# Query projection of heads 2 to 15 by seven block products for a pair of heads, in an eight-core attention and feed-forward layer

## The edit

Heads 0 and 1 stay as they were. The other 14 go in seven pairs. The product of a pair (2048 x 256 weights, 1024 tokens) is cut into 2 by 2 blocks, the sum of 2048 into halves, the 256 columns into the two heads, the tokens into the two chunks, and is worked out with seven products of 8 matmuls in place of eight. GpSimd makes five sums of weight blocks for each pair and four of token blocks once, each in four operations (the fourth, a difference, overwrites the block that it is taken from); VectorE makes a fifth, also in place and in four operations. All seven products of a pair go through bank 7 one after the other: two are copied out by ScalarE (`keep_product`), five are taken off by VectorE in eight operations on 128x512 float32 (`query_drain`). Output weights of heads 2, 3 and 8 to 11 are loaded after the last product, and the projection takes the heads in another order. Two groups of semaphores of the last stage are merged into one each.

```diff
-QBLOCKS = {9: (0, 0, 1, 2), 10: (0, 1, 3, 2), 11: (0, 3, 7, 2), 0: (0, 7, 10, 1), 1: (0, 10, 16, 1),
-           3: (1, 0, 4, 1), 4: (1, 4, 6, 1), 5: (1, 6, 11, 1), 6: (1, 11, 13, 1), 7: (1, 13, 16, 1)}
+NPAIR = 7
+QORDER = (2, 5, 1, 3, 4, 7, 6)
+
+
+LATE = (2, 3, 8, 9, 10, 11)
+PROJECTED = tuple(h for h in range(HEADS) if h not in LATE) + LATE
+
+
+PAIR_UNITS = {2: ((0, 4), (1, 4)), 5: ((3, 4), (5, 4)), 1: ((6, 5), (7, 3)), 3: ((9, 3), (10, 5)), 4: ((12, 4), (13, 4)), 7: ((16, 4), (18, 4)), 6: ((20, 1), (21, 2), (22, 5))}
+
+
+def query_work():
+
+    work = {0: [("direct", 2, 0, 10)], 1: [("direct", 2, 10, 16)], 4: [("direct", 3, 0, 5)],
+            5: [("direct", 3, 5, 10)], 6: [("direct", 3, 10, 16)]}
+    for p in range(1, NPAIR + 1):
+        for k in QORDER:
+            units = PAIR_UNITS[k]
+            if p == 1:
+                units = {2: ((2, 8),), 5: ((8, 8),), 1: ((10, 4), (11, 4)), 3: ((12, 5), (13, 2), (14, 1)), 4: ((16, 4), (17, 4)), 7: ((19, 4), (20, 4)), 6: ((22, 2), (23, 6))}[k]
+            elif p == NPAIR and k == 6:
+                units = ((24, 8),)
+            n = 0
+            for u, m in units:
+                work.setdefault(24 * (p - 1) + u, []).append((p, k, n, n + m))
+                n += m
+            assert n == 8
+    return work
+
+
+QWORK = query_work()
+QDRAINS = {}
+for _p in range(1, NPAIR + 1):
+    for _k in (1, 3, 4, 7, 6):
+        _u = ({1: 12, 3: 15, 4: 18, 7: 21, 6: 24} if _p == 1 else
+              {1: 8, 3: 11, 4: 15, 7: 19, 6: 23})[_k]
+        if _p == NPAIR and _k == 6:
+            _u = 27
+        QDRAINS.setdefault(24 * (_p - 1) + _u, []).append((_k, _p))
+QKEEPS = {}
+for _p in range(1, NPAIR + 1):
+    QKEEPS[24 * (_p - 1) + 2] = (0, _p)
+    QKEEPS[24 * (_p - 1) + (9 if _p == 1 else 6)] = (1, _p)
...
-    wq = [at(f"a_wq{i}", 152 + X + 4 * i, [128, MCN * 128], BF16) for i in range(3)]
+    wq = [at(f"a_wq{i}", 152 + X + 4 * i, [128, MCN * 128], BF16) for i in range(2)]
+    wp = [at(f"a_wp{i}", (16, 32)[i], [128, 7168], BF16) for i in range(2)]
+    xq1 = at("a_xq1", 190 + X, [128, 8 * 512], BF16)
+    xq6 = at("a_xq6", 8, [128, 8 * 512], BF16)
+    xq7 = [at(f"a_xq7{i}", (198 + X, 214)[i], [128, 4 * 512], BF16) for i in range(2)]
+    qa0 = at("a_qa0", 206, [128, 512], F32)
+    qb = at("a_qb", 208, [128, 512], F32)
+    qc = at("a_qc", 210, [128, 512], F32)
+    qt = at("a_qt", 212, [128, 512], F32)
...
+    def qa(p):
+
+        return qa0 if p % 2 else qraw[1]
+
+    def query_rows(n):
+
+        if n < 4:
+            return qraw[n % 2].ap()
+        return (qb, qc, qraw[0], qa(n // 4))[n % 4].ap()
+
+    def query_ready(eng, n):
+
+        if n < 4:
+            eng.wait_ge(qcp_done, n + 1)
+        else:
+            eng.wait_ge(qres_done, 4 * (n // 4 - 1) + (1, 3, 4, 2)[n % 4])
+
+    def query_used(eng, n):
+
+        if n >= 0:
+            eng.wait_ge(qr_step, 4 * n + 3)
+            eng.wait_ge(sqq_done, n + 1)
...
+        def load_pair(p):
+
+            for i in range(2):
+                q.dma_start(wp[p % 2].ap()[:, i * 2048:(i + 1) * 2048],
+                            dwq[2 * p + i]).then_inc(wp_in[p % 2], 16)
+
+        def pair_sums(p, first, last):
+
+            w = wp[p % 2].ap()
+            q.wait_ge(wp_in[p % 2], 32 * ((p + 1) // 2))
+            for i, (dst, one, two, op) in enumerate((
+                    (5120, 2048, 3072, ALU.add), (4096, 0, 1024, ALU.add),
+                    (6144, 0, 3072, ALU.add), (1024, 1024, 3072, ALU.subtract),
+                    (2048, 2048, 0, ALU.subtract))[first:last], first):
+                if i >= 3:
+                    q.wait_ge(wp_done, 5 * (p - 1) + 3)
+                q.tensor_tensor(w[:, dst:dst + 1024], w[:, one:one + 1024], w[:, two:two + 1024],
+                                op).then_inc(wp_done, 1)
+
+        def x_pair(dst, one, two, op):
+
+            for i in range(4):
+                q.tensor_tensor(dst(i), one[:, i * 1024:(i + 1) * 1024],
+                                two[:, i * 1024:(i + 1) * 1024], op).then_inc(xq_done, 1)
+
+        b11, b21 = xlT[1].ap()[:, 0:4096], xlT[1].ap()[:, 4096:8192]
+        b12, b22 = xlT[0].ap()[:, 0:4096], xlT[0].ap()[:, 4096:8192]
+
+        def square_q(n):
+
+            query_ready(q, n)
+            if n < 2:
+                q.wait_ge(n2k_mm, 15 + n)
+            else:
+                q.wait_ge(n2q_mm, n - 1)
+            q.tensor_tensor(sqq[n % 2].ap(), query_rows(n), query_rows(n),
+                            ALU.mult).then_inc(sqq_done, 1)
+
+        def load_wo(*heads):
+            for h in heads:
+                q.dma_start(wo[h].ap(), dwo[h]).then_inc(
+                    wo_in1 if h in LATE else wo_in0, 16)
+
         q.wait_ge(xln_done, NT)
-        for h in range(3):
+        for h in range(2):
             q.dma_start(wq[h].ap(), dwq[h]).then_inc(wq_in[h], 16)
-        for h in range(HEADS):
-            for n in (2 * h, 2 * h + 1):
-                q.wait_ge(qcp_done, n + 1)
-                if h == 0:
-                    q.wait_ge(n2k_mm, 15 + n)
-                else:
-                    q.wait_ge(n2q_mm, n - 1)
-                q.tensor_tensor(sqq[n % 2].ap(), qraw[n % 2].ap(), qraw[n % 2].ap(),
-                                ALU.mult).then_inc(sqq_done, 1)
-            q.wait_ge(q_mm, 2 * h + 2)
-            if h + 3 < HEADS:
-                q.dma_start(wq[h % 3].ap(), dwq[h + 3]).then_inc(wq_in[h % 3], 16)
-            if h == 0:
-                q.wait_ge(v_mm, NT)
-                q.wait_ge(k_mm, 4 * G)
-            if h < 12:
-                q.dma_start(wo[h].ap(), dwo[h]).then_inc(wo_in0, 16)
-        for h in range(12, HEADS):
-            q.dma_start(wo[h].ap(), dwo[h]).then_inc(wo_in1, 16)
+        load_pair(1)
+        q.wait_ge(t_mm, 2 * NT)
+        q.wait_ge(t_ev[0], 8)
+        q.wait_ge(t_ev[1], 8)
+        x_pair(lambda i: xq1.ap()[:, i * 1024:(i + 1) * 1024], b11, b22, ALU.add)
+        pair_sums(1, 0, 5)
+        x_pair(lambda i: xq7[i // 2].ap()[:, i % 2 * 1024:(i % 2 + 1) * 1024], b21, b22, ALU.add)
+        square_q(0)
+        square_q(1)
+        q.wait_ge(k_mm, 4 * G)
+        x_pair(lambda i: xq6.ap()[:, i * 1024:(i + 1) * 1024], b11, b12, ALU.add)
+        load_wo(0, 1)
+        q.wait_ge(v_mm, NT)
+        load_pair(2)
+        square_q(2)
+        square_q(3)
+        q.wait_ge(q_mm, 4)
+        q.wait_ge(xq_done, 12)
+        x_pair(lambda i: b21[:, i * 1024:(i + 1) * 1024], b21, b11, ALU.subtract)
+        square_q(4)
+        pair_sums(2, 0, 3)
+        square_q(5)
+        pair_sums(2, 3, 5)
+        for p in range(1, NPAIR):
+            q.wait_ge(qk_mm, 7 * p)
+            if p + 2 <= NPAIR:
+                load_pair(p + 2)
+            else:
+                load_wo(4, 5, 6, 7)
+            square_q(4 * p + 2)
+            square_q(4 * p + 3)
+            if p + 2 <= NPAIR:
+                pair_sums(p + 2, 0, 2)
+            square_q(4 * p + 4)
+            if p + 2 <= NPAIR:
+                pair_sums(p + 2, 2, 4)
+            if p + 1 == NPAIR:
+                load_wo(12, 13, 14, 15)
+            square_q(4 * p + 5)
+            if p + 2 <= NPAIR:
+                pair_sums(p + 2, 4, 5)
+        q.wait_ge(qk_mm, 7 * NPAIR)
+        load_wo(2, 3, 8, 9, 10, 11)
+        square_q(4 * NPAIR + 2)
+        square_q(4 * NPAIR + 3)
...
+        def query_product(p, k, first, last):
+
+            i = QORDER.index(k)
+            if first == 0:
+                if i == 0:
+                    if p == 1:
+                        e.wait_ge(qcp_done, 3)
+                    else:
+                        e.wait_ge(qres_done, 4 * (p - 1))
+                    e.wait_ge(wp_done, 5 * p - 4)
+                elif i == 1:
+                    e.wait_ge(wp_done, 5 * p - 3)
+                    e.wait_ge(qkeep_done, 2 * p - 1)
+                    if p == 1:
+                        e.wait_ge(qcp_done, 4)
+                elif i == 2:
+                    e.wait_ge(wp_done, 5 * p - 2)
+                    e.wait_ge(qkeep_done, 2 * p)
+                    e.wait_ge(xq_done, 4)
+                elif i == 3:
+                    e.wait_ge(qv_step, 4 * p - 3)
+                    e.wait_ge(xd_done, 4)
+                elif i == 4:
+                    e.wait_ge(qres_done, 4 * p - 3)
+                    e.wait_ge(xq_done, 16)
+                elif i == 5:
+                    e.wait_ge(wp_done, 5 * p - 1)
+                    e.wait_ge(qres_done, 4 * p - 2)
+                else:
+                    e.wait_ge(wp_done, 5 * p)
+                    e.wait_ge(qres_done, 4 * p - 1)
+            for c in range(first, last):
+                right = {1: lambda: xq1.ap()[:, c * 512:(c + 1) * 512],
+                         2: lambda: xlT[1].ap()[:, c * 512:(c + 1) * 512],
+                         3: lambda: xlT[0].ap()[:, c * 512:(c + 1) * 512],
+                         4: lambda: xlT[1].ap()[:, (8 + c) * 512:(9 + c) * 512],
```

(122 more changed lines are left out.)

## The program it belongs to

```python
x = x + attention(layernorm(x))        # x: 4 x 2048 tokens x 2048
x = x + ffn(layernorm(x))              # 5632 hidden, integer weights with zero point 128

def attention(x):                      # 16 heads of 128; 4 groups of keys and values
    q = einsum('bim,ghmd->bghid', x, w_aq)      # the part that is changed
    k = einsum('bim,gmd->bgid', x, w_ak)
    v = einsum('bim,gmd->bgid', x, w_av)
    q, k = rope(q), rope(k)
    p = softmax(causal(q @ k.T * 128 ** -0.5))
    return einsum('bghid,ghdm->bim', p @ v, w_ao)
```

## Baseline

| | us |
|---|---|
| time, median of 3 runs (1344.03 to 1376.47) | 1370.07 |
| time of the profiled execution | 1342.24 |
| span of its slowest core | 1340.7 |
| TensorE matmuls busy | 1299.2 (97%) |
| VectorE busy | 994.4 (74%) |
| ScalarE busy | 692.2 (52%) |
| GpSimd busy | 126.8 (9%) |
| query matmuls (line 760), busy | 125.6 |
| chain that ended last: TensorE, DMA, VectorE | 92%, 3%, 1% |

### Profiler output for the unedited kernel

The page is one execution under the profiler, slowest core; times in us unless marked ns, Lnnn a source line. Parts: engine busy times, 40 slices in busy tenths (PEclk is TensorE's granted clock), DMA queues, the critical chain, the costliest instruction groups (busy, mean ns, idle before and its releaser), DMA issues.

```text
span 1340.7 us, 22741 instructions; the slowest of 8 cores (1337.7 to 1340.7 us)
## 1 busy us (share of the span) xinstructions
PE 1299.2 (97%) x7219; PEld 648.6 (48%) x7360; DVE 994.4 (74%) x1657; ACT 692.2 (52%) x766; POOL 126.8 (9%) x212
## 2 busy tenths in 40 slices
PE   2999999999998999999999999999999999999998
PEld 2555466666664444444444444444444444444443
DVE  5488667777774456878778778787787849977897
ACT  5576177777774344555455544555445654334400
POOL 1000011211111000000000000000000200010000
PEclk9999999999999999999999999999999999999999
DMA  9963133333208632544554455444554897699723
GB/s 234 240 214 57 19 63 74 69 64 64 48 2 164 212 128 95 122 79 84 95 95 81 79 93 95 88 78 87 95 94 78 136 178 127 120 180 197 119 63 126
DMA packets 41587, 145.31 MB, mean 108 GB/s; under 512 B 5120, under 2 KB 5248, under 8 KB 37504
## 3 DMA queue, kind: packets, MB, share of 16 engines
q0 software_dynamic: 25344, 90.19, 39.1%
q1 hardware_dynamic: 16128, 53.66, 12.8%
HBM read 217.23 MB, written 16.78 MB: 175 GB/s over the span
## 4 chain that ended last, share of the span: by engine, by line
PE 92%; DMA 3%; issue 2%; DVE 1%; ACT 1%; SPq 0%; POOL 0%; DVEq 0%; ACTq 0%; POOLq 0%
PE ps L923 39%; PE ps L1020 16%; PE ps L875 8%; PE ps L760 8%; PE ps L821 5%; PE ps L793 5%; PE ps L722 4%; PE ps L709 4%; DMA e_wd<-w_d 2%; PE ps L685 1%; DMA a_xst<-x_kv 1%; PE ps L890 1%; PE ps L832 1%; PE ps L775 1%; ACT a_PT L1123 0%
## 5 line engine op out<-in xcount | busy, mean ns | idle before, releaser
L923 PE MATMUL ps<-c_x2T,d_ws 128*128 128x512 bf16 x1349 | 309.3, 379 | 1.4
L923 PE MATMUL ps<-d_xs,d_ws 128*128 128x512 bf16 x1002 | 233.1, 379 | 1.3 <-issue 0.2
L1134 ACT ACTIVATE d_ws<-d_ws,s_zpv 128x2048 bf16<-128x2048 bf16 x86 | 167.3, 1992 | 110.9 <-DMA d_ws<-w_gu 110.8
L923 PEld LDWEIGHTS ps<-c_x2T,d_ws 128*128 128x128 bf16 x1376 | 134.5, 98 | 161.9
L1123 ACT ACTIVATE a_PT<-ps,s_nbq 128x1024 bf16<-128x1024 f32 (+1 forms) x192 | 169.1, 902 | 45.9 <-PE ps L793 26.3
L1020 PE MATMUL ps<-e_wd,e_ga 128*128 128x512 bf16 x863 | 189.9, 379 | 0.9
L923 PEld LDWEIGHTS ps<-d_xs,d_ws 128*128 128x128 bf16 x1024 | 100.1, 98 | 120.7
L1446 DVE TENSOR_TENSOR d_ws<-d_ws 128x1024 bf16<-128x1024 bf16 x215 | 134.9, 686 | 19.2 <-ACT d_ws L1134 19.1
L1020 PEld LDWEIGHTS ps<-e_wd,e_ga 128*128 128x128 bf16 x880 | 86.1, 98 | 103.8
L1199 ACT ACTIVATE e_wd<-e_wd,s_zpv 128x2048 bf16<-128x2048 bf16 (+1 forms) x48 | 87.7, 1861 | 79.8 <-DMA e_wd<-w_d 79.8
L760 PE MATMUL ps<-a_xlT,a_wq 128*128 128x512 bf16 x474 | 125.6, 379 | 1.8 <-DVE s_qmx L1334 0.5
(11 more groups left out here) (113 smaller groups left out, 1500.7 us busy)
## 6 DMA issues: line engine op xcount, KB each, us to landing
d_ws<-w_gu POOLq DMA_DIRECT2D x86, 512.0 KB, 8.2
e_wd<-w_d POOLq DMA_DIRECT2D x40, 512.0 KB, 9.7
a_xst<-x_kv SPq DMA_DIRECT2D x15, 1024.0 KB, 10.4
a_wq<-w_q POOLq DMA_DIRECT2D x16, 512.0 KB, 6.4
a_wo<-w_o POOLq DMA_DIRECT2D x16, 512.0 KB, 8.6
c_xo<-x_kv SPq DMA_DIRECT2D x8, 1024.0 KB, 7.5
r_buf<-c_rt SPq DMA_DIRECT2D x8, 1024.0 KB, 5.0
e_rsl<-r_buf SPq DMA_DIRECT2D x32, 256.0 KB, 8.2
```

Of the source, the lines that this page charges most:

```text
L923: mm = e.matmul(bank(m_bank(q, k)), weights(q, w0 + c * 128, 128), moving[k](c), start=(c == 0), stop=(c == 7))
L1134: s.activation(half, half, AF.Identity, bias=zpv.ap()).then_inc(wz_done, 1)
```

## Measured

The kernel now needs 6.5% more time.

The changed kernel takes 1431.09 us (median of 4, 1430.37 to 1432.09). Beside it, on the same chip, the kernel before took 1343.6 and 1344.0 us; the ratio is 1.0649, 95% interval [1.0636, 1.0662], or 87 us more. In some executions, of either kernel, the cores of one die or of both show a lower clock than usual and the time is longer; all times and ratios here are of the other executions. The span of the slowest core in the profile is 1429.5 us.

The account below looks back on a forecast made before the run. TensorE was taken to bound the kernel; the 12 us of matmuls saved nearly all go back on VectorE, and token differences and late weights add 1 to 3 us. From 1342 that gives about 1344, stated as 1346, range 1331 to 1378.

Parts of the forecast that it names:

- that side: Whole kernel: slower by over 2%, chance 0.09; within 2% had 0.9, faster by over 2% 0.01.
- TensorE bounds the stage, and 56 matmuls fewer are 12 us: Attention stage: TensorE busy 198.14 of 200 us; 8 of 64 matmuls fewer for each of seven pairs save 12 us.
- where 30.0 was forecast: Attention stage: TensorE would need 30.0 us a pair after the change, against 31.7 before.
- VectorE's eight more operations of 0.68 us fill it to 29.5 us a pair: VectorE in each pair: eight added operations of 0.68 us raise its work from 24.1 to 29.5 us.
- GpSimd's share rises to a half, and a sum takes 2 us: GpSimd: five weight sums a pair, about 2 us per sum of 1024, raise its busy share from 18% to a half.
- The step that failed: VectorE's bf16 masks: 0.48 us beside GpSimd against 0.29 alone; 16 a pair add about 1.2 us, making 30.7.
- where 31.6 was forecast: Attention stage: a pair takes 31.6 us, as VectorE's waits remain and one bank takes seven products in turn.
- Token sums and late output weights, 1 to 3 us together: Outside the per-pair work: four token-difference operations once and six output weights coming late add 1 to 3 us together.
- The strongest way to the other side: Drains and masks bunch in four or five units of each pair; TensorE stalls 5 us a pair: 1375 us or more.

## Review

### Why the prediction was wrong

It said 1346 us (1331 to 1378), no measurable change; the kernel takes 1431, 6.5% more. Its chances gave 0.09 to that side.

**The main cause** is that GpSimd's operations on SBUF keep VectorE out. While one runs, a VectorE operation that reads only SBUF (masks, rotations of the query, the 128x2 operations of the softmax bound and bias) stands until it is done: masks of 2.09 us in place of 0.29, rotations of up to 2.60 in place of 0.69. The masks stand between an exponential and the next matmuls, and the bias that comes of the bound stands before a head's exponentials, so TensorE stands too: it waited 33.3 us for masks (0.9 before), and ScalarE 42.4 us for biases (9.9 before). Taking the work away piece by piece, in ratios times 1343.7 us, gives the shares:

| left out of the changed kernel | us above the kernel before | worth |
|---|---|---|
| nothing | 87 | |
| sums on GpSimd (51) | 33 | 54 |
| and the squarings on GpSimd | 14 | 19 |
| and the eight VectorE operations of each pair | -2 | 16 |
| expected of 56 fewer matmuls | -12 | 10 |

In this order 73 us are GpSimd's, 16 VectorE's own new work, and 10 the seven products in their new places. (In each step the operations named were cut to 8 columns, with their waits kept; the first two squarings stayed whole. The squarings were there before too, but one at a time and seldom beside such an operation; the change puts two in a row behind the last product of a pair.) The shares depend on the order a little: with the VectorE operations left out first they are worth 26, the sums then 44 and the squarings 19, so 63 us for GpSimd. The reverse trial confirms the cause: the kernel before with 35 additional sums that nobody reads takes 1411 us, 66 more. The durations say the same: over the attention stage VectorE's operations took 82 us in all beyond the shortest of their own kind in the changed kernel, 66 in the kernel before with the additional sums, 6 in the kernel before, 20 with the sums cut short and under 1 with the squarings cut short too. (Differences over 0.08 us are counted; not all of them lie on the path.) GpSimd's lateness is no rival to its holds: the trace of the changed kernel shows no query product that waits for a sum.

Point by point:

- *TensorE bounds the stage, and 56 matmuls fewer are 12 us.* The first half held for the kernel before. Of the 12 us only 2 were seen even with all added work made short. The first two heads cost 7 us more there (the third head's bias comes at 205.61 us in place of 198.92), a pair then takes 31.3 us in place of 31.7, where 30.0 was forecast, and the last head 12.8 in place of 15.9, since no product is left for it. What keeps a pair from 30.0 wasn't separated further; TensorE's waits for the exponential rose from 2.1 to 6.2 us in the whole stage.
- *VectorE's eight more operations of 0.68 us fill it to 29.5 us a pair.* The durations were right (0.68 to 0.69 each). Without any hold by GpSimd they cost 16 us in all.
- *GpSimd's share rises to a half, and a sum takes 2 us.* Right: 44% of the stretches from 200 to 400, and 2.29 us a sum, of which a part is waiting for VectorE.
- ***The step that failed*: "VectorE's bf16 masks seem slower beside GpSimd", 0.48 in place of 0.29 us, 16 masks, 1.2 us a pair.** (16 times 0.19 is 3.0 us; 1.2 is right only if two masks in five run beside GpSimd, a share that isn't stated.) The row was read as a surcharge of 0.2 us on a mask. It was a wait: in the kernel before the mask started at 242.76, the squaring ended at 243.10, and the mask ended 0.14 us after it. What a wait costs goes with the length of what is waited for, and a sum is more than twice as long as a squaring; and it is not the masks alone that wait but the rotations and the 128x2 operations of the bound and bias too, which the rows of before couldn't show, as none of the 32 rotations (128 operations) there began during a squaring. A pair took 42 us (from the third head's bias at 232.80 to the eleventh's at 401.23 us, four pairs) where 31.6 was forecast, and it took 33.9 us with sums and squarings cut to 8 columns.
- *Token sums and late output weights, 1 to 3 us together.* The token sums were far from that. The third head's bias comes 34 us later than before (232.80 and 198.92 us) and 25 us later than with all sums cut short (207.67 us); the first pair's weight sums have a part in that. The late weights cost nothing that the traces show: the projection, once begun, takes 116.8 us, 116.6 before.
- *The strongest way to the other side*, drains and masks bunched, 5 us a pair and 1375 us: with all GpSimd sums cut to 8 columns the kernel took 1378.2 us, and a pair 36.9 us, but part of that was the squarings. That GpSimd might hold VectorE was no rival in the prediction at all.

That it is the holding and not the amount of work on VectorE is shown from two sides: 30 of the 35 weight sums moved to VectorE, 0.71 us each, brought 1411 us, 20 less; and the same sums on GpSimd in four pieces each brought 1409 us, 22 less, though GpSimd then worked longer.

TensorE's granted clock fell to 0.73 of 2.4 GHz in the stretch from 200 to 250 us, a mix of the two levels, after a stretch in which it was busy for 40.60 of 50 us. It goes with the sums: with them cut short it is 0.97 to 1.00 in every stretch from 200 to 400, at TensorE busy 43.3 to 45.4 of 50. What the clock cost can be estimated from the changed kernel's own cores: over its four executions their spans go from 1430.6 us at a mean clock of 0.965 to 1414.5 at 0.989, and a straight line through all 32 gives 0.3 us of span for each us of clock lost (one minus the mean clock, times the span). The slowest core of the profile (0.970) lost 43 us of clock, so by this estimate some 13 of the 54 us that the sums are worth went through the clock, and some 10 of the 20 and 22 us of the two trials just named, whose mean clocks are 0.993 and 0.992. A line shows what goes together and not what causes what, and no run separates the two.

The page "SBUF — State Buffer" of the Trainium skill, sections "Who interferes with whom" and "Summary: rules for kernel authors", states the rule at work for masks and rotations: two SBUF inputs on VectorE against a GpSimd instruction that reads SBUF, and the later one stands until the earlier has ended. The traces agree, with 2.15 us for rotations that begin during a GpSimd operation and 0.69 for the rest, and 0.69 us for maxima that read PSUM either way. A 128x2 float32 operation with a single input in SBUF was held as well here, 1.00 us in place of 0.15.

### What to carry to other kernels

An idle GpSimd isn't free help for a busy VectorE: before work is moved there, count the VectorE operations that read only SBUF and will run at the same time and lie on the path, small ones included, and charge each the length of the GpSimd operation, not a few tenths of a microsecond. If it must go there, cut it into short operations, keep them out of the stretches with such operations, and don't put several in a row. In a profile, look at the longest of a group, not its mean, and when an operation is slower beside another, look whether it ends when the other ends: then it waits, and the price is the other's length.

### What the runs showed of the hardware

- A run of GpSimd operations without a gap can keep VectorE out over more than one of them: 5.44 us for a 128x2 operation beside three sums of about 2.1 us each, 2.27 us for a mask beside two squarings of 1.04. In other places VectorE got in at the end of one (the mask of 2.09 us between the two sums at 296.23, where the program makes the second sum wait for the first).
- The hold works both ways: squarings of 1.04 us took 1.49 to 1.56 us in the changed kernel where a rotation or another VectorE operation with both inputs in SBUF had begun just before, and a sum took 2.29 us in the mean, 2.12 where it met none and 2.17 in the kernel before with additional sums.
- GpSimd sums of 8 columns (0.24 us) held next to nothing: the rotations that started beside one took 0.68 to 0.73 us.
- A VectorE operation need not have two inputs in SBUF to be held: the bias (128x2 float32, one input) took 1.00 us in place of 0.15, twice, and ended 0.03 us after the squaring beside it.
- A held operation counts as busy: with the additional sums VectorE was busy for 155.06 of 200 us (151.81 before), while less was done.
- One sum of 1024 bf16 columns took 0.71 us on VectorE and 2.29 us on GpSimd.
